# Toeplitz matrices of a long convolution: built by one-hot products, or read back from DRAM as shifted spans

**Trace summary.** One profiled execution on the slowest core, in us unless ns is written; L12 is line 12 of the kernel. 1 busy time (PEld: TensorE's weight loads), 2 busy tenths in 40 slices (PEclk: granted clock), 3 DMA queues, 4 the chain that ended last, 5 costly groups with the idle time before them and its releaser, 6 DMA issues.

```text
span 449.4 us, 11028 instructions
## 1 busy us (share of the span) xinstructions
PE 311.7 (69%) x4598; PEld 261.8 (58%) x4598; DVE 302.4 (67%) x782; ACT 214.0 (48%) x526; POOL 140.6 (31%) x156
## 2 busy tenths in 40 slices
PE   0039979969998200047957957658799789989890
PEld 0039869969996200035835546646678567858670
DVE  6974995325445599988979648977818962854402
ACT  2025033668998477769454713046723371350510
POOL 6965433310000199981741910000001200300303
PEclk9999995559999655559579878689999999989996
DMA  5999940000039899019994002000000000000000
GB/s 108 219 385 219 222 93 3 2 3 4 4 74 215 217 224 204 12 31 239 334 375 174 0 4 93 4 1 0 2 3 8 19 1 3 20 8 1 29 0 25
DMA packets 28112, 40.25 MB, mean 90 GB/s; under 512 B 2748, under 2 KB 24478, under 8 KB 25630
## 3 DMA queue, kind: packets, MB, share of 16 engines
q1 hardware_dynamic: 26526, 36.33, 30.7%
q0 software_dynamic: 1536, 3.22, 1.9%
HBM read 19.55 MB, written 20.97 MB: 90 GB/s over the span
## 4 chain that ended last, share of the span: by engine, by line
PE 48%; DVE 31%; ACT 7%; issue 6%; POOL 6%; DMA 0%; SPq 0%; DVEq 0%; ACTq 0%; POOLq 0%
PE psum L434 10%; PE psum L461 8%; PE psum L639 7%; PE psum L628 6%; DVE st L1033 5%; PE psum L409 4%; DVE h L1157 2%; PE psum L609 2%; PE psum L594 2%; DVE work L1199 2%; ACT h L794 1%; PE psum L526 1%; DVE work L1197 1%; PE psum L581 1%; DVE work L1201 1%
## 5 line engine op out<-in xcount | busy, mean ns | idle before, releaser
L1431 POOL DMA_INDIRECT out_rows<-work,small x16 | 15.8, 986 | 169.3 <-DVE work L1297 166.2
L1387 POOL TENSOR_TENSOR work<-h,rwb 128x1024 f32<-128x1024 f32 x15 | 34.8, 2364 | 61.0 <-DVE h L1025 61.0
L434 PE MATMUL psum<-s4in,shift 64*64 64x64 f32 x1024 | 47.5, 270 | 2.3 <-DVE h L988 2.3
L434 PEld LDWEIGHTS psum<-s4in,shift 64*64 64x64 f32 x1024 | 47.0, 184 | 2.7 <-issue 2.7
L461 PE MATMUL psum<-work 64*64 64x72 f32 x1024 | 40.0, 306 | 9.3 <-issue 5.9
L1025 DVE TENSOR_TENSOR h<-h,work 128x576 f32<-128x576 f32 x32 | 24.2, 758 | 33.0 <-ACT work L710 32.8
L461 PEld LDWEIGHTS psum<-work 64*64 64x64 f32 x1024 | 34.1, 192 | 11.5 <-issue 9.9
L628 PE MATMUL psum<-h 128*128 128x272 f32 x128 | 33.1, 413 | 6.3 <-ACT h L757 6.3
L757 ACT ACTIVATE work<-psum 128x256 f32<-128x256 f32 (+1 forms) x40 | 15.2, 384 | 44.9 <-PE psum L566 30.3
L639 PE MATMUL psum<-h,work 128*128 128x272 f32 x128 | 32.7, 402 | 0.0
L628 PEld LDWEIGHTS psum<-h 128*128 128x128 f32 x128 | 24.6, 197 | 13.8 <-ACT h L757 8.4
(11 more groups left out here) (250 smaller groups left out, 809.4 us busy)
## 6 DMA issues: line engine op xcount, KB each, us to landing
out_rows<-h SPq DMA_DIRECT2D x18, 512.0 KB, 6.7
h<-in_txt SPq DMA_DIRECT2D x16, 512.0 KB, 30.5
h_rows<-h SPq DMA_DIRECT2D x4, 2048.0 KB, 14.4
work<-in_img SPq DMA_DIRECT2D x1, 3072.0 KB, 22.2
work<-in_pos_emb SPq DMA_DIRECT2D x2, 512.0 KB, 24.8
h_rows<-h SPq DMA_DIRECT2D x4, 256.0 KB, 9.3
h<-in_w SPq DMA_DIRECT2D x1, 1024.0 KB, 4.9
work<-in_w SPq DMA_DIRECT2D x1, 1024.0 KB, 5.3
```

Source lines behind the costliest of these rows:

```text
L434: ins = mm(o[64 * g:64 * g + 64], shift[:, S - 1 - t:2 * S - 1 - t], kk[:, u * UCH:(u + 1) * UCH], start=True, stop=True)
L1387: pool.tensor_tensor(rw_products[:, p, :], h0[:, p, :], row1(rwb[:, :], RW_TILE), ALU.mult).then_inc(s["rwprod"], 1)
```

**Starting point.**

| what | value |
|---|---|
| median of 3 runs | 448.26 us (446.76 to 450.52) |
| the profiled execution | 451.39 us, span 449.4 us |
| PE busy (TensorE) | 311.7 us, 69% |
| DVE busy (VectorE) | 302.4 us, 67% |
| ACT busy (ScalarE) | 214.0 us, 48% |
| POOL busy (GpSimd) | 140.6 us, 31% |
| mean granted TensorE clock | 0.839 |
| L434, building products, PE | 47.5 us in 1024 instructions |
| L461, convolution products, PE | 40.0 us in 1024 instructions |
| L434 in the chain of waits | 10% of the span |
| L461 in the chain of waits | 8% of the span |

**Task.**

```python
z = patches(x) @ W.T + b + pos_emb           # 16 image tokens
h = concatenate([z, txt], axis=1)            # 64 x 144 x 256
# block 1: S4 layer along the 64 rows, one kernel k of 64 taps for each channel
v = Bcat[:, None] * Ccat[None]               # rank 1: four products
cauchy = 1.0 / (z[None, None, :] - w[:, :, None])
r = einsum('abhn,hnm->abhm', v, cauchy) * dt
k_f = (r[:1, :1] - r[:1, 1:] * r[1:, :1] / (1 + r[1:, 1:])) * 2 / (1 + omega)
k = irfft(k_f)                               # (256, 64)
xn = layernorm(h)
h = h + silu(causal_convolution(xn, k) + xn * D)
# block 2: a router picks 17 of 144 tokens of each row; attention and a feed-forward
# block run on them, and they are written over the rows (h + layernorm(h))
```

**Modification.** The 64 taps are written by a DMA behind 63 rows of zeros into a DRAM tensor `lags`, 127 rows of 64 channels for each quarter of the channels. Partition s of `toep` then is a span of 64 consecutive rows of it, 16 KB, that begins s rows earlier for each s. One indirect DMA loads a quarter (2 MB); three are issued before the convolution, the fourth when the first quarter has been convolved. The building products and ScalarE's copies are gone. Groups hold 16 channels in place of 8, in two slots of PSUM in place of three. The loads of the image (by halves of the patch dimension) and of the text (by token halves) are shared out over the queues of SP and ACT. The spectrum runs in two halves of the channels on partitions 0 to 32 and 64 to 96. Position and bias rows are added by one more product in the embedding's sum, and ScalarE moves the embedding to `h0`. GpSimd's products of B, C and P are taken two at a time, and half of `rhsB`'s work goes to ScalarE. The store of `h1_rows`, before in two halves of the channels with the first at the convolution's middle, is issued once, after the last addition, from two queues. Thirty products with no use run ahead of the convolution.

```diff
-EARLY = 2 * 4
-LATE = 16
-GRP = 8
+GRP = 16
 NGRP = D // GRP
 BCH = 4
 GB = GRP // BCH
-CSLOT = 3
-TCH = 16
+CSLOT = 2
+WARM = 30
...
-SETS = ((1, 2, 3), (4, 5), (0,), (6, 7), (8,))
-ACT_ROWS = {0: (8, 24), 1: (32, 40), 3: (48, 56), 4: (64, 67)}
-POOL_ROWS = {0: (24, 32), 1: (40, 48), 2: (0, 8), 3: (56, 64), 4: (67, 69)}
-DVE_ROWS = (69, 72)
-TOEP_AFTER = {1: range(0, 1), 2: range(1, 5), 3: range(5, 8)}
...
+        lags = nc.dram_tensor("lags", [NU * (2 * S - 1), UCH], F32, kind="Internal").ap()
...
-        toep = wf[:, 18432:30720].rearrange("p (n t c) -> p n t c", t=S, c=TCH)
+        toep = wf[:, 18432:30720].rearrange("p (r t c) -> p r t c", t=S, c=UCH)
...
+        def lag_rows(lo, hi):
+            return lags.rearrange("(u r) c -> r u c", u=NU)[lo:hi]
+        lag_values = lags.rearrange("r c -> (r c)").rearrange("(x o) -> x o", o=1)
...
         def channels(n, turned):
-            ch = n * GRP + BCH * turned
-            return xn[:, :, ch:ch + BCH]
+            ch = n * GRP + GRP // 2 * turned
+            return xn[:, :, ch:ch + GRP // 2].rearrange("p j (b c) -> p b j c", c=BCH)
         def convolved(n, turned):
-            return psum[:, GB * (n % CSLOT) + turned, 0:BCH * POS].rearrange("p (j c) -> p j c", c=BCH)
+            b = GB * (n % CSLOT) + GB // 2 * turned
+            return psum[:, b:b + GB // 2, 0:BCH * POS].rearrange("p b (j c) -> p b j c", c=BCH)
+        def load_text(eng, c, g):
+            lo = (c - 1) * CH + 64 * g
+            eng.dma_start(h0[64 * g:64 * g + 64, pos_of(c), :], a["txt"][:, lo:lo + CH, :]).then_inc(s_txt[c], 16)
+        def keep_rows(eng, g):
+            rows, h = h1_rows.rearrange("(s t) d -> s t d", t=TOK), slice(64 * g, 64 * g + 64)
+            eng.dma_start(rows[:, 8 * g:8 * g + 8], h0[h, 0:8]).then_inc(s["h1out"], 16)
+            eng.dma_start(rows[:, 16 + 64 * g:80 + 64 * g], h0[h, 8:POS]).then_inc(s["h1out"], 16)
...
+            def text(c):
+                load_text(sp, c, 0)
+            sp.dma_start(wT, a["wT"]).then_inc(s["img"], 16)
+            sp.dma_start(img[:, 0:KC // 2], a["img"][:, 0:KC // 2]).then_inc(s["img"], 16)
+            for c in (2, 3):
+                text(c)
...
-            rows = h1_rows.rearrange("(s t) d -> s t d", t=TOK)
-            for half in range(2):
-                d = slice(half * D // 2, (half + 1) * D // 2)
-                added(sp, NGRP // 2 * (half + 1))
-                for g in range(2):
-                    h = slice(64 * g, 64 * g + 64)
-                    sp.dma_start(rows[:, 8 * g:8 * g + 8, d], h0[h, 0:8, d]).then_inc(s["h1out"], 16)
-                    sp.dma_start(rows[:, 16 + 64 * g:80 + 64 * g, d], h0[h, 8:POS, d]).then_inc(s["h1out"], 16)
-                if half == 0:
-                    sp.wait_ge(s["conv"], NGRP)
-                    for i, w in enumerate(("wq", "wk", "wv", "wo")):
-                        sp.dma_start(wsm[:, i], a[w].rearrange("(c p) d -> p c d", p=P)).then_inc(s["wload"], 16)
-                    sp.dma_start(base, a["base"]).then_inc(s["tokload"], 16)
+            sp.wait_ge(s["kk"], 1)
+            sp.dma_start(lag_rows(S - 1, 2 * S - 1), kk.rearrange("p (u c) -> p u c", u=NU)).then_inc(s["lag"], 16)
+            sp.wait_ge(s["conv"], NGRP)
+            for i, w in enumerate(("wq", "wk", "wv", "wo")):
+                sp.dma_start(wsm[:, i], a[w].rearrange("(c p) d -> p c d", p=P)).then_inc(s["wload"], 16)
+            sp.dma_start(base, a["base"]).then_inc(s["tokload"], 16)
+            added(sp, NGRP)
+            keep_rows(sp, 0)
...
-            pe.wait_ge(s["x"], 1)
-            pe.wait_ge(s["rhs"], 1)
-            for f in range(HF):
-                o = psum[0:FR, 4 + f // 8, (f % 8) * 64:(f % 8) * 64 + 64]
-                mm(o, er[:, f, :], rhsA[:, f].rearrange("p c e -> p (c e)"), start=True, stop=False)
-                ins = mm(o, ei[:, f, :], rhsB[:, f].rearrange("p c e -> p (c e)"), start=False, stop=True)
-            ins.then_inc(s["q"], 1)
             def embed(j):
                 for k in range(KC):
-                    ins = mm(embedded(j), img[:, k, j, :], wT[:, k, :], start=(k == 0), stop=(k == KC - 1))
+                    mm(embedded(j), img[:, k, j, :], wT[:, k, :], start=(k == 0), stop=False)
+                if j == 0:
+                    pe.wait_ge(s["pos"], 80)
+                ins = mm(embedded(j), which, pos_rows[:, j * D:(j + 1) * D], start=False, stop=True)
                 if j % 2:
...
+            for j in range(2):
                 embed(j)
-            pe.wait_ge(s["const"], 144)
+            pe.wait_ge(s["x"], 1)
+            pe.wait_ge(s["rhs"], 2)
+            for f in range(HH):
+                for part, stat, mov in ((0, er, rhsA), (1, ei, rhsB)):
+                    for g in range(2):
+                        o = psum[64 * g:64 * g + FR, 6 + f // 8, f % 8 * 64:f % 8 * 64 + 64]
+                        ins = mm(o, stat[:, f + HH * g, :], mov[:, f + HH * g].rearrange("p c e -> p (c e)"),
+                                 start=(part == 0), stop=(part == 1))
+            ins.then_inc(s["q"], 1)
+            for j in range(2, 6):
...
-            pe.wait_ge(s["kk"], 1)
-            pe.wait_ge(s["shift"], 1)
-            pe.wait_ge(s["embv"], CH // 2)
-            def build(u, t, o):
-                for g in range(2):
-                    ins = mm(o[64 * g:64 * g + 64], shift[:, S - 1 - t:2 * S - 1 - t], kk[:, u * UCH:(u + 1) * UCH],
-                             start=True, stop=True)
-                return ins
-            for m in range(EARLY):
-                u, k = divmod(m, 4)
-                if u >= 1:
-                    pe.wait_ge(s["toep"], m - 3)
-                for i in range(16):
-                    ins = build(u, 16 * k + i, psum[:, 2 * k + i // 8, i % 8 * UCH:i % 8 * UCH + UCH])
-                ins.then_inc(s["built"], 1)
-            pe.wait_ge(s["toep"], EARLY)
+            def idle_products(n, b):
+                for _ in range(n):
+                    mm(psum[:, b, 0:D], ident[:, :], rwb[:, :], start=True, stop=True)
+            pe.wait_ge(s["const"], 80)
+            idle_products(WARM, 7)
             pe.wait_ge(s["xna"], len(ACT_ROWS))
             pe.wait_ge(s["xnp"], len(POOL_ROWS))
             pe.wait_ge(s["xnv"], 1)
             for n in range(NGRP):
                 if n >= CSLOT:
                     pe.wait_ge(s["sil"], n - CSLOT + 1)
-                if n * GRP in (2 * UCH, 3 * UCH):
-                    pe.wait_ge(s["toep"], EARLY + 8 * (n * GRP // UCH - 1))
-                for i in range(BCH):
+                if n * GRP % UCH == 0:
+                    pe.wait_ge(s_toep[n * GRP // UCH], 16)
+                for i in range(GRP // 2):
                     for g in range(2):
                         h = half(g)
                         for turned in range(2):
-                            ch = n * GRP + BCH * turned + i
-                            o = psum[half(g ^ turned), GB * (n % CSLOT) + turned, i:BCH * POS:BCH]
-                            ins = mm(o, toep[h, toep_of(ch), :, ch % TCH], xn[h, :, ch], start=True, stop=True)
+                            ch = n * GRP + GRP // 2 * turned + i
+                            o = psum[half(g ^ turned), GB * (n % CSLOT) + GB // 2 * turned + i // BCH, i % BCH:BCH * POS:BCH]
+                            ins = mm(o, toep[h, ch // UCH % UHELD, :, ch % UCH], xn[h, :, ch], start=True, stop=True)
                 ins.then_inc(s["conv"], 1)
-                if n < LATE:
...
+            act.dma_start(img[:, KC // 2:KC], a["img"][:, KC // 2:KC]).then_inc(s["img"], 16)
+            for c in (2, 3):
+                load_text(act, c, 1)
             act.wait_ge(s["s4in"], 32)
             fn(s4v[:, 0, :], s4in[:, 0, :], ACT.Exp).then_inc(s["act_s4"], 1)
             fn(s4v[:, 1, :], s4in[:, 1, :], ACT.Exp).then_inc(s["act_s4"], 1)
+            fn(not_own, c_e, ACT.Copy, scale=-1.0).then_inc(s["er2"], 1)
+            for c in (4, 5):
+                load_text(act, c, 1)
+            act.wait_ge(s["er"], 1)
+            fn(er2, er, ACT.Square).then_inc(s["er2"], 1)
+            for c in (1, 6, 7, 8):
+                load_text(act, c, 1)
+            act.wait_ge(s["er2"], 1)
+            act.wait_ge(s["vres"], 1)
+            for e in range(HG):
+                fn(rhsB[:, :, 0:4, e].rearrange("p f c -> p c f"), s4v[:, 8:12, :], ACT.Identity, scale=c_e[:, e:e + 1])
+                ins = fn(rhsB[:, :, 4:8, e].rearrange("p f c -> p c f"), s4v[:, 4:8, :], ACT.Identity,
+                         scale=not_own[:, e:e + 1])
+            ins.then_inc(s["rhs"], 1)
...
+            def place(i):
+                act.wait_ge(s["emb"], i + 1)
+                fn(h0[:, 2 * i:2 * i + 2, :].rearrange("p j d -> p (j d)"), psum[:, i if i < 2 else 1 + i, :],
+                   ACT.Copy).then_inc(s["embv"], 1)
             for n in range(len(SETS)):
+                if n == 1:
+                    for i in range(CH // 2):
+                        place(i)
```

(135 more changed lines are left out.)

92 lines of the change are left out of this document (42 added, 50 removed).

**Predicted.** Up to the router the chain of spectrum, taps, Toeplitz matrices and convolution was taken as the bound, with ScalarE bounding the convolution. 448 - 21 - 23 = 404 us, with 4 us allowed for contention: 408 us, range 396 to 425.

**After the run.** Run time went down by 3.8%.

The changed kernel took 432.75 us (median of 4 runs, 430.35 to 434.55), the kernel before 449.39 us (median of 4 runs, 446.76 to 453.14; the table of the profile before has the first three of them). The ratio is 0.962 with a 95% interval of 0.953 to 0.971: faster by 3.8%, or 16.6 us, where 41 were forecast. The profiled run took 434.55 us, span 432.3 us.

A forecast was written before the change was run, and what follows sets the result against it.

The forecast's parts named there:

- the new 37 us: Convolution: 16 groups of 16 channels with the first and last take about 37 us in place of 60.6, 23 us gained.
- the convolution starts at 73 us, 21 us sooner: Ahead of the convolution: statistics and norms run without PE's help until about 73 us, so 21 us are gained, not 27.
- 27 us of building: Ahead of the convolution: the change removes 27 us of building Toeplitz matrices on PE.
- fed earlier: Spectrum, ahead of the convolution: fed earlier and halved in width, it should be done some 12 us sooner.
- until about 73 us: Between spectrum and convolution: statistics and norms run on without PE's help until about 73 us; the layer norm ends last.
- a group of 16 channels costs ScalarE 2.0 us and sets the pace, 37 us in all: Convolution: ScalarE is the bound, about 0.65 x 3 = 2.0 us per 16 channels, 16 groups about 37 us.
- a load of 2 MB takes 6 us and passes under the norms: Indirect loads ahead of the convolution: at about 378 GB/s each takes 6 us, most of it under the layer norm.
- they would crawl: Indirect loads: overlapping spans at odd addresses, 50 GB/s, 42 us a load, time about 515 us; chance of slower 0.04.
- the later store of h1 has time until its rows are needed: After the convolution: the store of h1 starts later but has some 59 us until its rows are needed.
- 4 us allowed: Whole kernel: 4 us added to the sum of 404 us for contention of the loads.

**Why the prediction was wrong in size and right in direction.**

**The main cause of the gain.** The convolution became 17.5 us shorter (60.6 to 43.1 us). It also began 2.3 us sooner, and the stretch behind it was 2.7 us longer. It became shorter because the products that built Toeplitz matrices, and ScalarE's copies of them, no longer stand between its groups. Before, 16 groups of 8 channels with building took 34 us, and the 16 without it ran at 1.27 us each, 20 us. ScalarE in the timeline of the kernel before, first two groups with a copy (L714) between them and then two without, shows the two paces, 1.97 and 1.27 us:

```profile
121.69 0.41 ACT L708 ACTIVATE work<-psum 128x288 f32<-128x288 f32 x1
...
122.96 0.60 ACT L714 ACTIVATE work<-psum 128x512 f32<-128x512 f32 x1
123.66 0.41 ACT L708 ACTIVATE work<-psum 128x288 f32<-128x288 f32 x1
...
138.44 0.41 ACT L708 ACTIVATE work<-psum 128x288 f32<-128x288 f32 x1
...
139.71 0.41 ACT L708 ACTIVATE work<-psum 128x288 f32<-128x288 f32 x1
```

Putting groups of 8 channels in three slots back, with nothing built between them, left the stretch at 42.9 us and the time at 431.9 us, so the width of the groups is not the cause. No run put the building alone back, and none parts the products from the copies. A second part is two stalls of TensorE, 2.15 and 3.77 us, that stood beside the store of the h1 rows and are gone. The chain of waits of the kernel before shows them as "issue", time in which TensorE waited for nothing that the profile shows (start, length, what):

```profile
142.01 2.15 issue
144.15 4.35 PE psum L461 x128
148.50 3.77 issue
152.27 0.76 PE psum L461 x10
```

With half of that store put back, a stall of 1.8 us returned and the stretch was 2.3 us longer. The 14 us and the 5.9 us make 20 us, and 17.5 were measured; the slower reads of the weights (below) and the longer first and last groups work against them and were not taken apart. The 5.9 us of stalls stood in no term of the forecast: its 60.6 us held them, and the new 37 us had none.

**Forecast: the convolution starts at 73 us, 21 us sooner. Measured: 92.2 us, 2.3 us sooner.** This step failed, and it is the largest part of the miss. I removed 27 us of building and let the spectrum, "fed earlier", be done 12 us sooner; it was done at 53.8 us in place of 54.3. No row stood behind the 12 us, and I had no term for the arrival of what the operations read. The S4 inputs were there at 11.8 us in place of 3.2, beside the image. The bias rows, 8 KB, landed at 34.5 us, and the first embedding and behind it the products of the spectrum waited for them; those products began at 40.6 us. With all loads in the order of need, and nothing else changed, the products began at 25.8 us, the spectrum was complete at 42.8 us, the convolution began at 82.2 us and the kernel took 419.3 us, 13.5 us less. So the order of the loads explains 10.0 of the 19.2 us of start, and the 12 us of the spectrum were there to be had.

**The remaining 9 us of start** lie behind the spectrum. They were read from the trace of the kernel with the loads in order and not isolated by a run. There VectorE, on whose statistics and norms the start then hangs, was held for 6.6 us while GpSimd normalised thirteen rows, waited 3.4 us for ScalarE's square root and 1.3 us for ScalarE behind the last embedding. The forecast had "until about 73 us" for this stretch and no term for such waits. GpSimd had thirteen rows at once because the three indirect loads stand ahead of them in its queue and waited until 60.0 us for the store of the taps: a wait that the change itself brought. An embedding also takes 3.41 us of TensorE (2.79 + 0.62 for the added product of position and bias) where the old ones took 2.63; eight of them make 6 us, of which VectorE saw the 1.3 us. How much each wait is worth alone stays open.

**Forecast: a group of 16 channels costs ScalarE 2.0 us and sets the pace, 37 us in all.** ScalarE's cost was right (0.65 + 1.30 us). That it sets the pace was wrong: TensorE had become the bound at 2.46 us a group, so the stretch took 43.1 us. The new layout of `toep` keeps 64 channels side by side, and a channel's weights are then read in steps of 256 bytes, not 64. With steps of 64 bytes and the same shapes and bytes (each product then takes other numbers as its matrix) the stretch took 39.4 us: the step cost 3.7 of the 6.1 us by which that term was too small. I had taken over the old pace of the products without asking what the new layout does to their reads. In that kernel the groups took 2.01 and 2.34 us in turn, still above 2.0, and one stall of 0.8 us fell in; the other 2.4 us were followed no further.

**Forecast: a load of 2 MB takes 6 us and passes under the norms.** Right. The three loads were issued from 67.7 us on and moved 6.29 MB between about 69.6 and 85 us, some 5 us each; the convolution waited for VectorE's norms and not for them. That they would crawl, the way I named for a slower end, did not happen: the software queue held 389 GB/s.

**Forecast: the later store of h1 has time until its rows are needed.** Right. It was issued at 135.3 us and had landed at about 168 us; the first gather of its rows began at 191.6 us.

**Sum.** The forecast was 404 us and 4 us allowed. 404 + 19.2 (start) + 6.1 (pace) + 2.7 (longer stretch behind the last addition) = 432.0 us, against 432.75 measured. The last term lies within the 8 us by which that stretch varied among the profiled runs, so no cause is given for it.

**What to carry to other kernels.**

When work is taken off a chain, the next bound is often the arrival of data, so write down for each small load what is issued ahead of it: here one of 8 KB behind 5.8 MB held up the kernel more than the 6 MB of new traffic did, and with the position and bias rows alone moved ahead the convolution began 8.9 us sooner. Issue loads in the order of need, tables of some KB before megabytes, on both queues at once. And when a new layout of weights comes with a change, price the reads of it and not only the transfer.

**What the runs showed of the hardware.**

- **The pace of the convolution's small fp32 products did not follow the clock, that of the building products did.** The stretches of the kernel after (start:end, length, busy us of PE, PEld, DVE, ACT, POOL, then granted clock, DMA share, GB/s):

```profile
92.00:97.00 5.00, 4.82 (x124) 4.85 (x128) 0.04 (x1) 1.94 (x3) 0.00 (x0) 0.53 0.02 3
97.00:103.00 6.00, 6.00 (x164) 6.00 (x160) 3.79 (x3) 4.52 (x7) 0.00 (x0) 1.00 0.01 3
```

  The granted clock was 0.53 in the first stretch, near the lower level of 1.2 GHz, after 12.4 us without a product, and 1.00 in the second. So the thirty products with no use, which ended at 79.8 us, did not keep it up. ScalarE began its groups at 94.97, 97.43, 99.89 and 102.35 us, 2.46 us apart at either clock, while the step of the weight reads changed that pace. In the kernel before, 30 instructions of the convolution passed in 1.02 us at a granted clock of 0.50 (97.25 to 98.27 us) and in 1.02 us at 1.00 (108.55 to 109.57 us); 30 building instructions passed in 1.52 us at the first (98.27 to 99.79 us) and in 0.89 us at the second (109.57 to 110.46 us). The Trainium skill ("SBUF — State Buffer", section "Door 1: The DMA port swizzle") says that each access which crosses to a new line of 16 bytes pays a penalty. By that alone I would expect steps of 64 and of 256 bytes to cost alike. Here they do not: a weight load took 189 ns at 64 bytes (192 ns in the kernel before) and 213 ns at 256, and the measurement decides.
- **GpSimd can hold VectorE's two-input operations, even the smallest, for longer than one of its own.** An addition of 16 columns took 0.19 us alone and 6.39 us beside GpSimd's thirteen rows of 0.55 us each, ending as the last of them began; the statistics operation, with one input, kept its 2.7 us for eight rows throughout. The Trainium skill ("SBUF — State Buffer", section "SBUF: two separate sides") calls the port pair that the two engines share an exclusive lock, taken among others by GpSimd's operations and by VectorE's with two inputs in SBUF. The traces agree that one waits for the other, but not on how long. In the router's part, beside GpSimd's operations of 2.3 us each, VectorE got in after each of them in the kernel before (timeline) and was held for a whole run of them in the kernel after (chain of waits), where the next addition took 0.27 us:

```profile
178.77 2.00 DVE L885 TENSOR_TENSOR vec<-st 128x72 f32<-128x72 f32 x1
180.69 2.44 DVE L886 TENSOR_TENSOR vec<-st 128x72 f32<-128x72 f32 x1
```

```profile
158.96 11.24 DVE vec L907
```

  In the kernel after, at 46 to 51 us, two-input operations also passed between eight GpSimd rows at 0.28 to 0.53 us each. With the position and bias rows loaded first, and the same code in the router's part, the same addition took 2.02 us in place of 11.24. What decides between the two is not shown.
- **A second issuing queue is no lane of its own.** `s4c`, first on SP's queue with one small load ahead, took 10.6 us when ScalarE's queue had issued 1.5 MB at the same moment, against 2.05 us in the kernel before, where no second queue loaded. With ScalarE's loads held back until the S4 inputs had landed, and nothing else changed, it took 1.9 us. The Trainium skill ("DMA: Bandwidth & Descriptors", section "Issuing engines are not separate DMA queues") says that DMAs of all issuing engines interleave on the same 16 DMA engines; the trace agrees.
